# Rotating two heads by one product and one sum on GpSimd in a gated delta-rule kernel

**Trace summary.** How to read it: one execution, slowest core, us unless ns; L and a number is a source line. 1 busy time by engine, 2 the same in 40 slices (tenths; PEclk the granted TensorE clock), 3 DMA queues, 4 the chain that set the end, 5 groups by cost and what they waited for, 6 DMA issues and landing times. The chain is left out here.

```text
span 1364.1 us, 44698 instructions; the slowest of 8 cores (1350.3 to 1364.1 us)
## 1 busy us (share of the span) xinstructions
PE 945.7 (69%) x19886; PEld 750.5 (55%) x19886; DVE 979.2 (72%) x1369; ACT 622.8 (46%) x1224; POOL 692.0 (51%) x660
## 2 busy tenths in 40 slices
PE   1452608578779678877978887897877566866775
PEld 0121306466667557767867775785866423642453
DVE  6664298899889898786978879797784154635543
ACT  1343205465556554553654645365556243524441
POOL 3300725745636976757795675679620164117302
PEclk9675556776677777858777785776867787878876
DMA  3001000000000000000000000000000520000000
GB/s 75 0 31 40 8 3 5 6 6 5 6 7 3 6 4 6 8 5 8 6 10 8 8 8 5 9 5 11 9 3 7 157 70 0 1 1 0 0 1 10
DMA packets 42656, 19.10 MB, mean 14 GB/s; under 512 B 32806, under 2 KB 40272, under 8 KB 42464
## 3 DMA queue, kind: packets, MB, share of 16 engines
q1 hardware_dynamic: 41600, 15.88, 4.6%
q10 hardware_dynamic: 864, 0.36, 0.1%
HBM read 12.46 MB, written 3.77 MB: 12 GB/s over the span
## 5 line engine op out<-in xcount | busy, mean ns | idle before, releaser
L1120 POOL TENSOR_TENSOR delta_rotated<-delta_x,cs 128x512 f32<-128x512 f32 x208 | 279.9, 1368 | 234.4 <-ACT delta_x L994 218.4
L1152 POOL TENSOR_TENSOR delta_w<-delta_v,modew 128x512 f32<-128x512 f32 x64 | 84.1, 1343 | 162.5 <-PE ps_chain L870 162.5
L1123 POOL TENSOR_TENSOR delta_kq<-delta_rotated 128x256 f32<-128x256 f32 x208 | 158.0, 781 | 0.0
L801 PE MATMUL ps_wide<-delta_kq 64*64 64x128 f32 (+1 forms) x2048 | 96.6, 354 | 56.7 <-DVE delta_akq L1198 54.7
L1019 ACT ACTIVATE delta_akq<-delta_invt 32x1024 f32<-32x1024 f32 x64 | 130.2, 2035 | 1.2
L801 PEld LDWEIGHTS ps_wide<-delta_kq 64*64 64x64 f32 x2048 | 79.1, 201 | 71.7 <-DVE delta_akq L1198 69.1
L816 PE MATMUL ps_room<-turn,delta_kq 64*64 64x64 f32 x1920 | 47.7, 259 | 98.7 <-DVE delta_kt L1292 85.9
L1198 DVE TENSOR_TENSOR delta_akq<-ps_wide,delta_decay 128x1024 f32<-128x1024 f32 (+1 forms) x64 | 65.4, 1022 | 61.8 <-PE ps_wide L801 61.2
L870 PE MATMUL ps_chain<-delta_w,delta_akq 64*64 64x64 f32 x2048 | 94.3, 277 | 18.3 <-ACT delta_akq L1034 18.3
L870 PEld LDWEIGHTS ps_chain<-delta_w,delta_akq 64*64 64x64 f32 x2048 | 92.1, 190 | 25.7 <-ACT delta_akq L1034 25.7
L1067 ACT ACTIVATE ps_chain<-ps_chain,delta_gates 128x64 f32<-128x64 f32 x480 | 99.8, 401 | 2.8 <-PE ps_chain L853 2.4
(11 more groups left out here) (268 smaller groups left out, 2178.9 us busy)
## 6 DMA issues: line engine op xcount, KB each, us to landing
delta_since<-scratch_rows_s SPq DMA_DIRECT2D x128, 5.0 KB
kept_wqkv<-in_wqkv SPq DMA_DIRECT2D x2, 768.0 KB
wh<-in_Wh SPq DMA_DIRECT2D x10, 128.0 KB, 3.7
scratch_rows_s<-setup_rows SPq DMA_DIRECT2D x2, 640.0 KB
scratch_o_s<-delta_across SPq DMA_DIRECT2D x20, 64.0 KB, 2.5
scratch_gate_s<-setup_gate SPq DMA_DIRECT2D x2, 400.0 KB, 2.7
mix_oin<-scratch_o_s SPq DMA_DIRECT2D x1, 768.0 KB, 7.0
kept_w<-in_w SPq DMA_DIRECT2D x2, 341.0 KB
```

What stands on the lines that cost most here:

```text
L801: mm = nc.tensor.matmul(wide_kq[half(r), mode_at(e, g), 0:both, :], of_head[:, 0, :], of_head[:, 0:both, :], start=True, stop=True)
L1120: nc.gpsimd.tensor_tensor(rotated[r][:], x, cs[:, :, 2 * b + r], ALU.mult).then_inc(q["rot_product"], 1)
L1123: nc.gpsimd.tensor_tensor(kq[n.n % 2][:, 2 * b + r, :, j, :], rotated[r][:, 0], rotated[r][:, 1], ALU.add).then_inc(done, 1)
L1152: nc.gpsimd.tensor_tensor(w_[b][:], times(v_[:, b, :], M), over(modew[:, b * M:(b + 1) * M], DV), ALU.mult).then_inc(q["vm_ready"], 1)
```

**Old kernel.**

| what | before |
|---|---|
| time, median of 3 runs | 1363.97 us (1363.3 to 1366.01) |
| time of the profiled execution | 1365.94 us |
| span of the profiled core (slowest of 8) | 1364.1 us |
| spans of the eight cores | 1350.3 to 1364.1 us |
| VectorE (DVE) busy | 979.2 us, 72% |
| TensorE (PE) busy | 945.7 us, 69% |
| GpSimd (POOL) busy | 692.0 us, 51% |
| ScalarE (ACT) busy | 622.8 us, 46% |

**Computes.**

```python
def _rotary(x, cos, sin):
    d = x.shape[-1] // 2
    x1, x2 = (x[..., :d], x[..., d:])
    c = cos[:, None]
    s = sin[:, None]
    return jnp.concatenate([x1 * c + x2 * s, -x1 * s + x2 * c], axis=-1)
...
qr = _l2norm(_rotary(q, cos, sin)) * scale        # cos, sin: (mode, token, head, pair)
kr = _l2norm(_rotary(k, cos, sin))
...
def step(S, inp):
    q_t, k_t, v_t, b_g, b_beta = inp
    S = S * jnp.exp(b_g)[..., None, None]
    kv = jnp.einsum('mbhk,mbhkv->mbhv', k_t, S)
    dv = (v_t[None] - kv) * b_beta[..., None]
    S = S + k_t[..., :, None] * dv[..., None, :]
    o_t = jnp.einsum('mbhk,mbhkv->mbhv', q_t, S)
    return (S, o_t)
```

**Patch.** The table `cs` of cosines and sines is laid out with the head outermost, so that the entries of two neighbouring heads lie together. One lane is now rotated by one product of 128x1024 and one sum of 128x512. There is one buffer `rotated` of 1024 columns in place of two of 512. The sum waits for the product before it, and the next product waits for the sum before it. The code that fills the table in the setup writes the new layout, with the same number of operations.

```diff
-        turns = cs[:].rearrange("p k h g c -> p k (h g c)")
-        whole = sb("whole", [P, 2, HP * R])
+        turns = cs[:].rearrange("p h k g c -> p (h k g c)")
+        turns_of = cs[:].rearrange("p h k g c -> p k h (g c)")
+        whole = sb("whole", [P, 2 * HP * R])
...
-            flat = raw[:].rearrange("p k c -> p (k c)")
-            nc.gpsimd.tensor_tensor(turns[:, 0], flat, col[:, 2:3].broadcast_to([P, HP * R]), ALU.add)
-            nc.gpsimd.tensor_tensor(turns[:, 1], flat, col[:, 1:2].broadcast_to([P, HP * R]),
-                                    ALU.add).then_inc(q["shifted"], 1)
+            by_head = raw[:].rearrange("p (h g) c -> p h (g c)", h=H)
+            for k in range(2):
+                shift = col[:, 2 - k:3 - k].unsqueeze(2).broadcast_to([P, H, PAIRS * R])
+                sh = nc.gpsimd.tensor_tensor(turns_of[:, k], by_head, shift, ALU.add)
+            sh.then_inc(q["shifted"], 1)
...
-        rotated = [sb(f"rotated{k}", [P, 2, PAIRS, R]) for k in range(2)]
+        rotated = [sb(f"rotated{k}", [P, 2, 2, PAIRS, R]) for k in range(1)]
...
-                for r in range(2):
-                    if rotations[0] > 0:
-                        pool.wait_ge(*rotated_read[r])
-                    x = x_kq[j][:, 2 * b + r, :, half(n.j)].unsqueeze(2).broadcast_to([P, 2, PAIRS, R])
-                    nc.gpsimd.tensor_tensor(rotated[r][:], x, cs[:, :, 2 * b + r], ALU.mult).then_inc(q["rot_product"], 1)
-                for r in range(2):
-                    pool.wait_ge(q["rot_product"], 2 * rotations[0] + r + 1)
-                    nc.gpsimd.tensor_tensor(kq[n.n % 2][:, 2 * b + r, :, j, :], rotated[r][:, 0], rotated[r][:, 1],
-                                            ALU.add).then_inc(done, 1)
-                    rotated_read[r] = (done, count + 2 * b + r + 1)
+                if rotations[0] > 0:
+                    pool.wait_ge(*rotated_read)
+                heads = slice(2 * b, 2 * b + 2)
+                x = x_kq[j][:, heads, :, half(n.j)].rearrange("p h a c -> p (h a) c").unsqueeze(2)
+                nc.gpsimd.tensor_tensor(rotated[0][:].rearrange("p h a g c -> p (h a) g c"), x.broadcast_to([P, 4, PAIRS, R]),
+                                        cs[:, heads].rearrange("p h a g c -> p (h a) g c"),
+                                        ALU.mult).then_inc(q["rot_product"], 1)
                 rotations[0] += 1
+                pool.wait_ge(q["rot_product"], rotations[0])
+                nc.gpsimd.tensor_tensor(kq[n.n % 2][:, heads, :, j, :], rotated[0][:, :, 0], rotated[0][:, :, 1],
+                                        ALU.add).then_inc(done, 2)
+                rotated_read[:] = done, count + 2 * b + 2
...
-                "cs", [P, 2, H, PAIRS, R]
+                "cs", [P, H, 2, PAIRS, R]
```

More of the change, by code:

```diff
@@ L1965, in build @@
                 nc.sbuf_tensor("wh", [P, H, HEADW], F32) as wh, \
-                nc.sbuf_tensor("cs", [P, 2, H, PAIRS, R], F32) as cs, \
+                nc.sbuf_tensor("cs", [P, H, 2, PAIRS, R], F32) as cs, \
                 nc.sbuf_tensor("turn", [P, H * PAIRS, DK], F32) as turn:
```

**Forecast.** VectorE's block inversion and, in most full periods, TensorE's chain were taken to set the delta stage's period, with POOL ahead. Terms of +6 and -5 us summed to +1 us: 1365 us, 8 times in 10 between 1356 and 1373.

**Effect.** The edit cost 0.85% of the run time.

| what | before | after |
|---|---|---|
| time, median of 4 runs | 1364.99 us | 1376.89 us |
| ratio, 95% interval | | 1.0085, 1.0057 to 1.0113 |
| time of the profiled execution | 1365.94 us | 1379.49 us |
| spans of the eight cores, mean | 1355.5 us | 1367.1 us |
| GpSimd (POOL) busy, slowest core | 692.0 us | 661.9 us |

The change made the kernel 0.85% slower, by 11.9 us. It did what the instructions' own durations promise: POOL is busy for 30 us less. VectorE, which got no different work, is busy for 23 us more.

What follows compares the result with a forecast made beforehand.

Steps and rivals of the forecast that it cites:

- A lane's two instructions take 0.3 us less than its four, about 31 us of POOL's time, nearly all in slack: POOL's rotation: 2.36 us product plus 1.26 us sum, exposed waits eating part; 104 lanes make at most 31 us.
- VectorE gets about one product through per GpSimd instruction, six instead of nine in each of three periods: Delta stage, keys-only periods with rotation under the small products: instructions twice as long, six products through instead of nine.
- The three periods with keys only, whose keys come late, lose about 2 us each, +6 us: Delta stage, VectorE's inversion beside POOL's rotation: about 2 us later in each of three periods, +6 us.
- The four later periods of this kind hide it in VectorE's wait for TensorE: Four full periods whose rotation runs under the small products: the delay disappears in VectorE's wait for TensorE.
- Long stands are broken up, and rotations end about 1 us sooner in two periods, -5 us: VectorE beside POOL: stands like the 8.07 us shortened (about 2.5 us in two places), rotations sooner; -5 us.
- The sum of +1 us: Whole kernel: +6 us from late-key periods against -5 us from broken stands and earlier rotations, giving 1365 us.
- the rival in which the exposed waits let VectorE pass freely: POOL idles often enough, shorter rotation counts every period: about 1357 us; faster by over 0.2% had chance 0.29.

**Why the prediction was wrong.**

VectorE inverts 16 sub-chunks, one after the other, and a period is the time from the start of one inversion to that of the next. Each inversion opens with seven small products of 4 to 196 columns, each followed by a reduction. In every second period GpSimd gets its keys late, and then its rotation of them runs beside these products.

The main cause of the measured outcome: VectorE's small products in the block inversion stand until the GpSimd instruction in flight ends, and the change nearly doubled the length of these instructions, from 1.26 and 0.71 us to 2.36 and 1.27 us. Where the rotation of the keys falls into the small products and VectorE's inversion is what ends last, that costs 3.0 to 5.5 us a period. There are three such periods, those that rotate the keys of sub-chunks 2, 4 and 6, +13.9 us together (mean of the cores); the rest of the stage gave 2.9 us back, and the kernel took 11.9 us more. With wide instructions for the keys of these three sub-chunks alone, 12 of 104 lanes, the kernel was 0.76% slower than before (0.59% to 0.93%); with narrow instructions everywhere, but the new table, the single buffer and the exposed waits kept, it took what the kernel before takes (ratio 0.9998, 0.9984 to 1.0012).

Point by point:

- *A lane's two instructions take 0.3 us less than its four, about 31 us of POOL's time, nearly all in slack.* Right in size and place: POOL is busy 30 us less (692.0 to 661.9 us). But a sum now starts 0.14 us after its product's end and the next product 0.15 us after the sum, so a lane takes 3.92 us from start to start instead of 3.83. The rotation became no shorter: where its instructions took less, two exposed waits took it back.
- *VectorE gets about one product through per GpSimd instruction, six instead of nine in each of three periods.* Right in the count. Before, nine products stood in such an inversion: the seven small ones, for 0.43 to 1.16 us each, and the first two of 128x512 behind them, for 1.65 and 1.76 us where each takes 0.69 us after. Now six stand, all small, for 1.12 to 2.36 us, every one until a GpSimd instruction ends.
- *The three periods with keys only, whose keys come late, lose about 2 us each, +6 us.* This is the step that failed, by its size: they lost 3.0, 5.4 and 5.5 us. The small part alone grew by 5.3 us (13.6 to 18.9). Here the small part is the stretch from the start of an inversion to the copy behind its small products. The two products of 128x512 that no longer stand gave 2.0 us back, so even by them alone 3.3 us were left. And the large products behind them now met other GpSimd instructions: all large products together gave back 2.2 us in the first of the three inversions, nothing in the second and 1.0 us in the third (the inversions grew by 3.1, 5.5 and 4.3 us). In the third the queries' wide instructions were among those met: a product of 128x1024 and one of 128x768 together took 5.22 us instead of 3.67 on core 0, and 2.09 us where nothing was in the way. The other 1.2 us of that period came behind the inversion, 0.8 us of it in VectorE's wait for TensorE.
- *The four later periods of this kind hide it in VectorE's wait for TensorE.* Largely right: their inversions grew by about 4 us, their periods by +0.9, -0.2, -0.4 and +0.2 us, and VectorE's wait for TensorE in them fell from 26.3 to 10.9 us (mean of the cores). With narrow instructions for the keys of the three earlier periods and wide ones elsewhere, the kernel still took 0.29% more (0.16% to 0.43%), so something outside the three costs a few microseconds. What it is stays open.
- *Long stands are broken up, and rotations end about 1 us sooner in two periods, -5 us.* The terms as written add up to 7 us (2.5 us in each of two places and 1 us in each of two periods) or to 4.5 us (2.5 us in all), not to 5. The first half happened: on core 0 the 8.07 us stand of the first inversion became stands of at most 2.27 us, and that period took 1.5 us less; a stand of 4.59 us in the seventh inversion went too, and that period took 4.5 us less. The second half did not, as a lane's rotation became no shorter. But 4.0 of the 4.5 us are no merit of the change: the seventh inversion came later by what the sixth period had lost, and on core 0 GpSimd's queue was through 6.8 us after its start instead of 11.2. With the keys of the three periods narrow and all else wide, the sixth was not lengthened, and the seventh took 58.4 us, beside 54.4 us after and 58.9 us before. With 256-column products in the three periods instead of 512-column ones it went the same way: the three took 2.2 us less and the seventh 2.1 us more. Yet a later start is not the only thing that shortens the seventh: with narrow instructions and exposed waits everywhere it took 56.3 us, with a sixth of 56.8 us beside 56.7 before.
- *The sum of +1 us, and the rival in which the exposed waits let VectorE pass freely.* The two terms of the sum were +13.9 us instead of +6 and -2.9 us (11.0 less 13.9) instead of -5, and the kernel took 1376.9 us instead of 1365. The rival did not come about: GpSimd pauses for 0.14 us, one product passes in it, and by the next product GpSimd's next instruction is in flight.

The Trainium skill, in "SBUF — State Buffer", section "Who interferes with whom", states that a VectorE instruction with two SBUF inputs contends with a GpSimd instruction that reads SBUF, and that a reduction never does. The same page of the Trainium skill, in its section "Terms", states that the port pair which the two engines share is held for a full instruction while the loser blocks. By that rule the loss is set by the length of one GpSimd instruction, as in the late-key periods of this case's runs: the longest stands are 0.66, 1.16 and 2.36 us beside products of 0.7, 1.26 and 2.36 us, and the reductions behind the small products took 0.16 to 0.36 us in every kernel. The stands of 8.07 and 4.59 us in the kernel before, which outlasted several instructions, do not come out of it.

**What to carry to other kernels.**

Merging instructions of an engine with slack saved nothing at the end here, and it lengthened each stand of the engine that had to wait for the one in flight. Before merging on GpSimd, look at what VectorE does in that stretch: a chain of short products from two SBUF operands paid one stand for nearly each product. There 512 columns were better than 1024, though GpSimd's rotation took longer; going on to 256 shortened the small products again, but no gain in time was shown, as a wait for TensorE took part of it. Elsewhere the width mattered little: wide instructions everywhere but there left the kernel 0.29% slower. And one lost stretch can move the next against GpSimd's queue, so read the sum of the periods and not one of them.

**What the runs showed of the hardware that was not expected.**

In the kernel before, POOL's instructions follow each other without a gap, and a small product could be shut out over the ends of several of them. On core 0 it stood 4.59 us at 476.77, through the ends of a sum at about 476.8, of another at 477.5, of two products and of a third sum, and went ahead only at 481.36, when the fourth sum had ended and POOL's queue was through (481.34):

```profile
476.14 1.39 POOL L1123 TENSOR_TENSOR delta_kq<-delta_rotated 128x256 f32<-128x256 f32 x2
476.77 4.59 DVE L1224 TENSOR_TENSOR delta_terms<-delta_blk,delta_inv 128x4 f32<-128x4 f32 x1
477.50 2.48 POOL L1120 TENSOR_TENSOR delta_rotated<-delta_x,cs 128x512 f32<-128x512 f32 x2
479.95 1.39 POOL L1123 TENSOR_TENSOR delta_kq<-delta_rotated 128x256 f32<-128x256 f32 x2
```

With the same widths but two waits of POOL on its own last instruction in every lane, the longest stand of a small product on core 0 was 1.17 us, and the first period took 47.9 us instead of 50.2:

```profile
L1227 DVE TENSOR_TENSOR delta_terms<-delta_blk,delta_inv x112: 165/482/1173, 168.6 to 1000.2; 128x4 f32<-128x4 f32 x16, 128x16 f32<-128x16 f32 x16, 128x36 f32<-128x36 f32 x16, 128x64 f32<-128x64 f32 x16
```

(The three numbers are minimum, median and longest in ns.) The 8 us stand of the first inversion is there on six of the eight cores in the kernel before (8.03 to 8.07 us). In the five kernels with exposed waits no small product stood longer than 2.36 us on any core, the length of one wide product. A gap in POOL's stream seems to be what lets VectorE in; that is argued from these stands and not shown by itself. Why VectorE is let in at some ends without a gap and shut out at others, these traces don't show.
